# Attention over MSA columns: fp32 score tiles by query row, block-diagonal values, projections in the layout of use

**Profile.** One profiled execution on the slowest core, in us unless ns is written; L12 is line 12 of the kernel. 1 busy time (PEld: TensorE's weight loads), 2 busy tenths in 40 slices (PEclk: granted clock), 3 DMA queues, 4 the chain that ended last, 5 costly groups with the idle time before them and its releaser, 6 DMA issues.

```text
span 447.3 us, 12542 instructions
## 1 busy us (share of the span) xinstructions
PE 349.4 (78%) x4491; PEld 217.5 (49%) x4492; DVE 343.0 (77%) x693; ACT 208.2 (47%) x343; POOL 246.7 (55%) x267
## 2 busy tenths in 40 slices
PE   0077878767778769679247899999999999999981
PEld 0076634444454445534013466666666666666640
DVE  6988699799999999966794577677677677677660
ACT  1047547847857757633900243443443443443430
POOL 5616357566656757661485165555565565555541
PEclk9997566578758577569767999999999999999995
DMA  8410002323321412603793234334323323324322
GB/s 197 118 45 1 2 1 74 119 97 96 97 94 51 137 51 95 176 17 79 205 305 136 89 48 61 59 47 63 55 47 58 59 47 59 59 47 62 57 23 23
DMA packets 24963, 35.30 MB, mean 79 GB/s; under 512 B 4992, under 2 KB 18304, under 8 KB 24160
## 3 DMA queue, kind: packets, MB, share of 16 engines
q1 hardware_dynamic: 16256, 24.46, 18.1%
q0 software_dynamic: 7488, 10.23, 14.3%
q10 hardware_dynamic: 1184, 0.14, 0.2%
HBM read 25.39 MB, written 9.44 MB: 78 GB/s over the span
## 4 chain that ended last, share of the span: by engine, by line
PE 55%; DVE 20%; issue 10%; ACT 5%; POOL 4%; DMA 2%; DVEq 1%; SPq 0%; POOLq 0%; ACTq 0%
PE bank L863 22%; PE bank L884 13%; PE bank L874 4%; DVE s_exp L1295 2%; PE bank L531 2%; DVE att L1329 2%; PE bank L851 2%; PE bank L759 2%; DVE v_exp L1348 2%; PE bank L646 2%; POOL v_exp L486 2%; DVE maxes L1288 2%; DVE q_exp L1363 2%; DMA token_rows<-z_stack 1%; DVE z_pair L1282 1%
## 5 line engine op out<-in xcount | busy, mean ns | idle before, releaser
L863 PE MATMUL bank<-w_exp,w_stage 128*128 x468 | 113.7, 379 | 1.2 <-DVE w_stage L1541 0.2
L515 POOL DMA_INDIRECT out_dram<-w_stage,gate x39 | 62.1, 1592 | 7.6 <-issue 7.6
L863 PEld LDWEIGHTS bank<-w_exp,w_stage 128*128 128x128 f16 x468 | 45.6, 97 | 41.8 <-issue 4.6
L406 POOL TENSOR_TENSOR w_exp<-w_stage,w_exp 128x1024 f16<-128x1024 f32 (+1 forms) x24 | 51.0, 2129 | 22.1 <-ACT w_exp L1023 22.1
L884 PE MATMUL bank<-w_exp,q_exp 128*128 x468 | 58.8, 276 | 2.1 <-DVE q_exp L1568 2.1
L1551 DVE TENSOR_TENSOR v_exp<-bank,x_rows 128x512 f32<-128x512 f32 x39 | 27.0, 692 | 35.7 <-PE bank L863 35.7
L1128 ACT ACTIVATE w_stage<-w_stage,gate 128x256 f32<-128x256 f32 x39 | 19.8, 508 | 68.8 <-DMA out_dram<-w_stage,gate 35.2
L884 PEld LDWEIGHTS bank<-w_exp,q_exp 128*128 128x128 f16 x468 | 42.3, 98 | 16.9 <-issue 11.6
L505 POOL DMA_INDIRECT w_stage<-token_rows,gate x39 | 39.0, 999 | 17.3 <-PE bank L851 11.8
L514 POOL TENSOR_TENSOR gate<-gate 1x1 f32<-1x1 f32 x39 | 7.1, 183 | 69.3 <-ACT w_stage L1128 68.2
L1120 ACT ACTIVATE q_exp<-bank 128x512 f16<-128x512 f32 x39 | 23.3, 597 | 27.6 <-PE bank L874 27.6
(11 more groups left out here) (248 smaller groups left out, 776.2 us busy)
## 6 DMA issues: line engine op xcount, KB each, us to landing
w_stage<-in_L_ffn_gate_w_dram SPq DMA_DIRECT2D x8, 512.0 KB, 3.4
w_stage<-in_L_ffn_up_w_dram SPq DMA_DIRECT2D x8, 512.0 KB, 3.5
w_stage<-in_L_ffn_down_w_dram SPq DMA_DIRECT2D x8, 512.0 KB, 3.5
x_rows<-in_x_dram SPq DMA_DIRECT2D x8, 256.0 KB, 5.9
out_dram<-x_rows SPq DMA_DIRECT2D x4, 512.0 KB, 5.9
token_rows<-z_stack SPq DMA_DIRECT2D x4, 512.0 KB, 6.0
x_rows<-in_L_ffn_gate_b_dram SPq DMA_DIRECT2D x1, 2048.0 KB, 11.9
z_stack<-in_L_ffn_up_b_dram SPq DMA_DIRECT2D x2, 1024.0 KB, 7.1
```

What stands on the lines that cost most here:

```text
L406: pool.tensor_tensor(lo, w_stage[:, k, :], hi, ALU.subtract).then_inc(s["w_lo_done"], 1)
L515: pool.indirect_dma_start(out, bass.IndirectOffsetOnAxis(t_scatter[:, b:b + 1], 0), yw[b % 2], None, compute_op=ALU.add).then_inc(s["y_sca ...
L863: mm = pe.matmul(GU[par][k][:], xs[par][:, c, :], w_exp[:, w * W_EXP + k * W_PIECE + c * FF:][:, bass.ds(e, FF)], start=(n == 0), stop=(n ...
```

**Timings so far.**

- time, median of 3: 447.67 us
- the profiled execution: its time / its span: 449.13 us / 447.3 us
- mean granted TensorE clock, share of 2.4 GHz: 0.842
- busy over the span: PE / DVE / ACT / POOL: 349.4 / 343.0 / 208.2 / 246.7 us
- attention stage: about 57 to 200 us; the experts' blocks from about 235 us
- VectorE in the stage, mean of one: L1363 spread low queries, L1338 gate sum, L1282 token copy: 0.367, 0.682, 0.86 to 1.32 us
- the same: L1295 subtract, L1313 reciprocal, L1329 gate, L1371 residual: 0.673, 0.343, 0.906, 0.474 us
- ScalarE in the stage, mean of one: L1018 exponential, L1023 weight conversion, L1013 tanh: 1.056, 1.043, 0.628 us
- TensorE score bias L660, two products: 0.60 to 0.99 us
- GpSimd L406 low part of a weight piece: 2.13 us

**Computes.**

```python
x = _ln(jnp.transpose(msa, (0, 3, 2, 1)), ln_m_g, ln_m_b)      # 1 x 256 columns x 32 rows x 64
bias = jnp.transpose(jnp.einsum('bijc,ch->bijh', p, Wb), (0, 3, 1, 2))[:, None]
q, k, v = heads(x @ Wq), heads(x @ Wk), heads(x @ Wv)          # 8 heads of 8
g = jax.nn.sigmoid(heads(x @ Wg + bg))
scores = jnp.einsum('blhnd,blhmd->blhnm', q, k) / sqrt_c + bias
w = jax.nn.softmax(scores, axis=-1)                            # over 32 rows m
attn = g * jnp.einsum('blhnm,blhmd->blhnd', w, v)
out = attn @ Wo + bo
...
x = x + out; t = to_tokens(x); t = t + ffn(_ln_t(t))           # 2048 tokens, 8 experts, top 2
```

**Patch.**

- Queries stay fp32 and are not spread; four masked fp32 copies of the keys are written by ScalarE straight from the accumulator. A score product has 32 query rows on its output partitions and four heads x 32 keys across: 64 fp32 products of 128 columns a step, where there were 192 fp16 ones of 32 columns.
- Values are projected with tokens on the partitions and copied by ScalarE into a block diagonal over four columns, with a column of ones in each block for the denominators.
- Gates are projected in channel rows. The attention result is transposed in fp32 first; the gate is applied to the transposed accumulator, and the value bias is added there as a column. The projection out is fp32.
- VectorE's transposes of values, spreading of queries, gate sum and token copy are gone. TensorE reads tokens where they lie in its unrolled steps, and in its loop from two buffers that DMA fills.
- The other engines are unrolled; only TensorE keeps a loop. GpSimd converts one of three weight pieces, and clears the value tiles ahead of the stage.
- The projection out of a step is issued one step after its attention, where it was two steps.

```diff
-            def scores(j, c, first=False):
-                for i in range(CHUNK):
-                    for g in range(2):
-                        r0 = 64 * c + 32 * g
-                        for part, k in ((0, k_hi), (0, k_lo), (1, k_hi)):
-                            mm = pe.matmul(dst[:, 32 * i:32 * i + 32],
-                                           q_exp[r0:r0 + 32, part, i, :, :].rearrange("p h n -> p (h n)"),
-                                           k[r0:r0 + 32, 32 * i:32 * i + 32], start=False, stop=(part == 1), ...)
+            def scores(j, par, first=False):
+                pe.wait_ge(s["k_ready"], GROUP * (j + 1))
+                if not first:
+                    pe.wait_ge(s["sub_ready"], 2 * j)
+                for c in range(2):
+                    for g in range(2):
+                        pe.matmul(bank[2 * c + g], pick[:],
+                                  bias_t[:, P * g:P * g + P].unsqueeze(1).broadcast_to([64, 4, P]), ...)
+                for q in range(4):
+                    for u in range(4):
+                        i = 4 * q + u
+                        for c in range(2):
+                            for g in range(2):
+                                r0 = 64 * c + 32 * g
+                                mm = pe.matmul(bank[2 * c + g][32 * u:32 * u + 32, P * q:P * q + P],
+                                               q_sb[par][r0:r0 + 32, 32 * i:32 * i + 32],
+                                               k_exp[r0:r0 + 32, :, 32 * i:32 * i + 32], ...)
+                mm.then_inc(s["s_ps"], 1)
...
+            def attend(j, c, par, first=False):
+                for h in range(HEADS):
+                    for q in range(4):
+                        mm = pe.matmul(av[32 * q:32 * q + 32, :, h, :],
+                                       e_t[:, c, h // 4, P * q + 32 * (h % 4):P * q + 32 * (h % 4) + 32],
+                                       v_tile[par][:, 4 * c + q, h, :, :], start=True, stop=True)
...
+            def pe_step(j, par, first=False):
+                z = tokens_of(j + 1, 1 - par)
+                project(j + 1, z)
+                if not first:
+                    turn_result(j - 1)
+                values(j + 1, z)
+                if not first:
+                    project_out(j - 1)
+                attend(j, 0, par, first=first)
+                scores(j + 1, 1 - par)
+                gates(j + 1, z)
+                attend(j, 1, par)
...
+            def values_out(j):
+                for u in range(GROUP):
+                    rows = slice(32 * u, 32 * u + 32)
+                    act.activation(v_tile[j % 2][rows, :, :, u, 0:D_HEAD],
+                                   bank[4][rows, :].rearrange("p (t h c) -> p t h c", t=8, h=HEADS),
+                                   ACT.Copy).then_inc(s["v_ready"], 1)
+            def keys_out(j):
+                for h in range(GROUP):
+                    act.activation(k_exp[:, h, :], bank[5], ACT.Identity, bias=kb_head[:, h:h + 1],
+                                   scale=head_mask[:, h:h + 1]).then_inc(s["k_ready"], 1)
...
+            def act_step(j):
+                queries_out(j + 1)
+                exps(j, 0)
+                keys_out(j + 1)
+                exps(j, 1)
+                weights_high(j, 0)
+                values_out(j + 1)
+                gate_tanh(j + 1)
+                weights_high(j, 1)
...
+            def apply_gate(j):
+                dve.scalar_tensor_tensor(out=att_t[:], in0=bank[7], scalar=vb_col, in1=gate[:, j % 2, :],
+                                         op0=ALU.add, op1=ALU.mult).then_inc(s["gated_ready"], 1)
...
+            def dve_step(j):
+                if j >= 1:
+                    normalise(j - 1, 0)
+                row_maxes(j, 0)
+                soften(j, 0)
+                if j >= 1:
+                    normalise(j - 1, 1)
+                row_maxes(j, 1)
+                if j >= 1:
+                    apply_gate(j - 1)
+                turn(j, 0)
+                soften(j, 1)
+                if j >= 1:
+                    add_rows(j - 1)
+                turn(j, 1)
```

More of the change, by code:

```diff
@@ L24 @@
 TOK = CHUNK * N_SEQ
-VCOL = GROUP * D_HEAD + GROUP
+VCOL = D_HEAD + 1
 Q_SCALE = float(D_HEAD) ** -0.5
@@ L84, in build @@
         ones_h = sb("ones_h", [P, P], fp16)
[L85 to L86 removed]
+        w_hi = sb("w_hi", [P, 4 * D_MODEL], fp16)
+        w_lo = sb("w_lo", [P, 4 * D_MODEL], fp16)
         bias_t = sb("bias_t", [64, 2 * P], fp16)
[L88 to L90 removed]
+        pick = sb("pick", [64, P], fp16)
         head_mask = sb("head_mask", [P, GROUP])
+        kb_head = sb("kb_head", [P, GROUP])
         small = sb("small", [P, 218])
         small_i = sb("small_i", [P, 2], i32)
[L94 removed]
+        maxes = sb("maxes", [P, 2, 2 * CHUNK])
         rden = sb("rden", [P, 2, 32])
[L96 removed]
+        wo_half2 = sb("wo_half2", [P, 2, D_MODEL])
         center = gate[:, 1, 0:P]
         before = k_lo[:, 384:512]
[L99 removed]
+        banks = ctx.enter_context(nc.psum_tensor("bank", [P, 8, 512], fp32))
+        bank = [banks[:, i, :] for i in range(8)]
         centred = [(bank[i], bank[i + 1]) for i in (0, 2, 6, 0)]
@@ L107, in build @@
         se_flat = s_exp[:].rearrange("p a b c -> p (a b c)")
-        qe_flat = q_exp[:].rearrange("p a b c d -> p (a b c d)")
-        ve_flat = v_exp[:].rearrange("p a b -> p (a b)")
+        k_exp = kq[:, 0:GROUP * TOK].rearrange("p (h t) -> p h t", h=GROUP)
+        q_sb = [kq[:, GROUP * TOK + TOK * i:GROUP * TOK + TOK * (i + 1)] for i in range(2)]
+        z_pair = [z_two[:, i, :] for i in range(2)]
+        qe_words = kq[:, 0:GROUP * TOK]
+        ve_flat = v_flat[:, 0:3072]
+        spare = [w_exp[:, 2 * W_EXP * e:2 * W_EXP * (e + 1)].bitcast(fp32) for e in (EXPERTS - 2, EXPERTS - 1)]
@@ L111, in build @@
+        z_words = spare[1][:, 0:2048]
+        par_flat = spare[1][:, 2048:]
         x_col = [t[:, 1024 * i:1024 * (i + 1)].rearrange("p (n l) -> p n l", n=4)
-                 for t, i in ((et_flat, 0), (et_flat, 1), (qe_flat.bitcast(fp32), 1))]
+                 for t, i in ((et_flat, 0), (et_flat, 1), (z_words, 1))]
         x_col = [[t[:, n, :] for n in range(4)] for t in x_col]
-        x_col.append([t[:, L_COL * n:L_COL * (n + 1)] for t in (proj, att_t) for n in range(2)])
+        x_col.append([t[:, L_COL * n:L_COL * (n + 1)] for t in (gate[:, 0, :], att_t) for n in range(2)])
@@ L125, in build @@
-        wb_sb = ve_flat[0:32, 960:968]
-        pr = [ve_flat[0:32, 1024 * i:1024 * (i + 1)].rearrange("p (i c) -> p i c", c=P_DIM) for i in (1, 2, 3)]
-        pair_s = att_n[0:32, :, :].rearrange("p a b -> p (a b)")
+        z_parts = [z_words.bitcast(fp16)[:, 1024 * h:1024 * (h + 1)].rearrange("p (t s d) -> p t s d", t=8, s=2) for h in range(2)]
+        w_raw = par_flat[:, 0:256]
+        w_fold = par_flat[:, 256:512]
+        pair_g = par_flat[0:32, 512:544]
+        pair_b = par_flat[0:32, 544:576]
@@ L128, in build @@
+        wb_sb = par_flat[0:32, 768:776]
+        pr = [spare[0][0:32, 1024 * i:1024 * (i + 1)].rearrange("p (i c) -> p i c", c=P_DIM) for i in range(3)]
+        pair_s = att_n[0:32].rearrange("p u c v -> p (u c v)")
         bn = g_pre[:, 0:96].rearrange("p (n s) -> p n s", s=6)
@@ L143, in build @@
         spare_row = small[:, 216:217]
-        minus_mean = att[:].rearrange("p q c v -> p (q c v)")[:, 0:P]
+        minus_mean = gate[:, 1, P:2 * P]
         wo_half = g_pre[:, 128:192]
[L147 to L150, removed]
+        z_flat = z_stack[:].rearrange("p l n -> p (l n)")
         z_stack_v = z_stack[:].rearrange("p (a l) (h n) -> p a l h n", a=2, h=2)
@@ L280, in _, with copy_tokens @@
                                  parts[k]).then_inc(s[f"w_in{k}"], 16)
+            def copy_tokens(j):
+                if j >= 4:
+                    sp.wait_ge(s["g_ps"], j - 1)
+                sp.dma_start(z_pair[j % 2], z_flat[:, PAIR * N_SEQ * j:PAIR * N_SEQ * (j + 1)])\
+                    .then_inc(s[f"z_in{j % 2}"], 16)
+            load_weights(0)
+            sp.wait_ge(s["zst_last"], 1)
+            sp.wait_ge(s["zst0"], QUADS)
+            sp.wait_ge(s["zst1"], QUADS - 1)
+            copy_tokens(2)
+            copy_tokens(3)
+            for j in range(PAIRS - 1):
+                if j >= 1 and j + 3 < PAIRS:
+                    copy_tokens(j + 3)
+                load_weights(j + 1)
             o_view = out[0:TOKENS, :].rearrange("(d h n) l -> h d n l", h=2, n=N_HALF)
             for part in range(2):
-                sp.wait_ge(s["x1_ready"], PAIRS * (part + 1))
+                sp.wait_ge(s["x1_ready"], 1 + PAIRS // 2 * (part + 1))
                 cols = slice(L_HALF * part, L_HALF * (part + 1))
@@ L343, in _ @@
             prep = steps(pool, s["w_prep"])
-            prep(pool.memset(w_fold, 0.0))
             prep(pool.memset(w_lo[64:128, :], 0.0))
-            prep(pool.memset(wo_parts[:], 0.0))
+            ones = steps(pool, s["ones_ready"])
+            for b in range(2):
```

(93 more changed lines are left out.)

517 lines of the change are left out of this document (145 added, 372 removed).

**Outcome.** New time over old: 0.9064, so faster.

| | before | after |
|---|---|---|
| time, median | 447.51 us (4 runs, 446.89 to 449.02) | 405.83 us (4 runs, 404.85 to 406.75) |
| ratio | | 0.9064, 95% interval 0.9032 to 0.9095 |
| span of the profiled execution | 447.3 us | 403.0 us |
| start of the span to the first score maximum | 61.7 us | 65.9 us |
| first to last score maximum | 121.7 us | 79.2 us |

The 44.3 us between the two spans are made up by the stretches before, between and behind the maxima: 4.2 us lost in the head, 42.5 won in the steps, 6.0 won behind them.

What follows compares the result with a forecast made beforehand. VectorE was taken to bound the old steps, a round trip through the scores the new ones at 14 us; 447.7 - 22 (steps) + 1.5 (clearing) - 3 (drain) gives 424 us, range 406 to 446.

Steps and rivals of the forecast that it cites:

- the gain that was foreseen in the steps: Seven and a half steps, each 2.9 us shorter, were to give about 22 us.
- VectorE sets the pace: Where the change acts in the old kernel, VectorE limits: busy 94.4 of 100 us, TensorE 75.1, ScalarE 67.2; steps about 17 us.
- A round trip takes over: In the new steps, waiting for scores once per step limits: 13.5 us at 2.4 GHz, 17 at 1.2, 14 taken.
- half the attention and all hand-overs: In the new step's round trip: hand-overs 0.8 us and half the attention 1 us.
- the VectorE part: From scores done: two maxima, one subtraction, normalise, gate and one transpose, about 6.7 us of the round trip.
- The score term: A step's 64 fp32 products on 32x32 pieces, four row groups overlapping: 3.5 us at 2.4 GHz, 7 at 1.2.
- roughly 11 us: VectorE's work left in a new step, where it was 17 us, after transposes, spreading, token copy, gate sum and one gating go.
- maxima and subtractions: VectorE operations of a step said to keep their elements, together 5.4 us.
- The clock: Granted clock was 0.70 and TensorE will be denser, so a step is taken as 14 us, not 13.5.
- VectorE stops being the limit: In the new steps VectorE, at roughly 11 us where it was 17, no longer limits; a round trip does.
- The slow side: Row groups do not overlap: scores some 14 us, steps 22 us or more, about 485 us; chance of slower 0.10.
- Head and drain: Head gains nothing and added GpSimd clearing may show 1 to 2 us; drain shorter by about 3 us.

**Why the prediction was wrong, and where it was right.**

The prediction was 424 us in a range of 406 to 446; 405.83 us was measured, just below it. The direction held; the gain that was foreseen in the steps, 22 us, was half of what came, 42.5.

**The main cause of the gain** is time taken off VectorE, its own work and its waits for GpSimd together. The seven steps went from 17.0 to 10.9 us each. With transposes, masked products and a sum of the kinds that were removed put back on VectorE alone, 7.4 us in a steady step where the change had won 6.1, the kernel took 449.63 us, as slow as before the change; VectorE then stood idle for 0.47 us of a step of 17.8, so its work, waits for GpSimd included, filled the step. From the other side: with about 2.5 us a step of VectorE's work cut from the old kernel 1.5 us came, with GpSimd's subtractions replaced by writes that read nothing 7.9 us, with both 18.6 us, so this side shows less than half of the 41.7 us. The new kernel takes away both at once, and more work than the cut did, since in it VectorE has no SBUF-to-SBUF copy, no product of two SBUF operands and no narrow remnants.

**"VectorE sets the pace" before the change** was right only by half. The 94% busy that it was read from counted waits: the token copy of 0.40 us showed as 1.32 and a gate product of 0.40 as 0.95, because a GpSimd operation of 2.13 us was under way. With 2.5 us of other VectorE work cut from a step, the copy grew to 2.34 us and the gate product to 1.36, and the kernel took 446.11 us instead of 447.65. A saving counted from busy times alone failed on the old kernel. In the change it came out near (about 6.9 us a step taken away by the rows of before, 6.1 won), since the change also removed operations that waited.

**"A round trip takes over, 13.5 us at the high clock and 17 at the low one, so 14"** is the step that failed. The steady round trip is 10.24 us, with the mean of the seven steps at 10.9. Its terms: scores 3.5 us foreseen at the high clock, 1.91 measured; bias 1.5 and 0.96; half the attention and all hand-overs 1.8 together and 1.2, because the attention hides behind the last subtraction, which is what the bias waits for; the VectorE part 6.7 and 6.1. The score term, the largest miss, rested on a price of some 14 us for a step's products without overlap, a quarter of it with four row groups overlapping. With their order changed so that hardly any pieces overlap, the products of a step took 8.05 us and the kernel 470.25 us; with row groups alone overlapping 2.73 us and 412.38 us; with all sixteen 32x32 pieces, as in the new kernel, 1.91 us. So half of the miss of 1.6 us was there with row groups alone, since a product by itself costs little over half of what was assumed, and the other half is the column groups, which overlap too. The Trainium skill, "TensorE: Matmul & The Clock Gate", Part 3, section "Measured speedup vs the span model", has sixteen pieces 10.6 times as fast as one by one for products of 512 columns; the runs here, with 128 columns in fp32, show 4.2 times (8.05 to 1.91 us).

**VectorE's own work of "roughly 11 us"** was too high as well, and would by itself have kept a step above the 10.24 us that was measured. It is busy 9.6 us of a steady step (ScalarE, put at about 11 us too, 10.1). The parts that the prediction took away add up to 6.9 of its 17 us and leave 10.2, not 11. Of what stays, the term that was off is maxima and subtractions, put at 5.4 us because they keep their elements: two of each now do the work of four, at 1.2 us instead of twice 0.67, 4.8 us together.

**The clock.** The estimate added half a microsecond a step for the clock, because 0.70 was granted before. From 84 to 144 us the new kernel was granted 1.00, with TensorE busy 76% of the time, where it had been 75% from 84 to 184 us before. The low share was no guide to what the new order of work would be granted. The rise goes with the shorter steps: the old kernel with both cuts, its products unchanged, was granted 0.87 there instead of 0.72, and the new one with VectorE's work put back 0.77. No run held the clock fixed, so its own part in the gain stays open.

**The first four steps** took 11.0 to 11.7 us, the later ones 10.2 to 10.4. Only the first of them ran at the low clock (0.66 from 60 to 80 us). In the second and third, at 1.00, TensorE stopped in the middle of the score products for 0.84 and 1.09 us with no cause that the profile shows, and VectorE waited 1.1 and 1.4 us for the scores:

```profile
96.61 0.83 PE L653 MATMUL bank<-kq 32*32 32x128 f32 x37
...
98.54 1.44 PE L653 MATMUL bank<-kq 32*32 32x128 f32 x91 [1.09 <-issue]
```

**That VectorE stops being the limit** did not hold. The 7.4 us put back on it made a steady step 7.4 to 7.5 us longer, so none of it could hide behind the scores. VectorE's own 9.6 us and the round trip are close to level. ScalarE looked like the limit at 98.5% busy and is not: with its value copies cut the kernel took 406.04 us.

**The slow side**, that row groups would not overlap and give about 485 us, asked 14 us of scores a step. Row groups do overlap; and with hardly any overlap of pieces the scores took 8.05 us and the kernel 470 us.

**Head and drain** were put at 1.5 us lost and 3 won; they were 4.2 lost and 6.0 won, nearly the same sum. GpSimd clears the value tiles for 6.2 us from 11.4 us on, and VectorE starts the centred columns 2.8 us later than before (24.8 against 22.0 us); that the one causes the other was not tested.

**What stays open.** The old kernel with both cuts was still 24 us above the new one. A third cut, of the fp16 split and the four spread query copies on ScalarE and GpSimd, left it at 427.57 us, so that chain held little of it. Between the spans of that kernel and the new one lie 23.9 us: 18.8 in the seven steps, 9.3 behind them, less 4.2 in the head. Some 2.3 us a step are VectorE work that the cuts left standing, by the trace; the rest was not isolated.

**What to carry to other kernels.**

Before counting on a share of busy time, look whether the engine's operations take longer than the same ones elsewhere: here a copy of 0.40 us that showed as 1.3 was waiting for GpSimd inside its busy time, and cutting other work lengthened that wait. Choose the layout so that VectorE reads accumulators instead of copying from SBUF to SBUF, and let small fp32 products rotate over all sixteen pieces of TensorE (405.83 us against 412.38 with one column group at a time). Test which of two nearly full engines sets the pace by taking work off one of them; here the fuller one, ScalarE at 98.5%, did not.

**What the runs showed of the hardware.**

- A VectorE copy from SBUF to SBUF started 0.07 us after a GpSimd subtraction of 2.13 us took 2.34 us; with GpSimd's subtractions replaced it took 0.40. A VectorE sum of two SBUF inputs took 2.49 instead of 0.69 us. Beside GpSimd's gate operation, a copy took 0.84 us and ended before it.
- 128 fp32 instructions of 128 columns on 32x32 pieces took 8.05 us one piece after another, 2.73 us with the four row groups of one column group rotating, and 1.91 us with all sixteen pieces rotating, at 2.4 GHz: the order of the pieces alone.
- The granted clock from 84 to 144 us rose from 0.72 to 0.87 when only work on VectorE and GpSimd was cut and TensorE's products stayed.
